# Decoder layer on one core: attention keys and values laid out by engines, and the program in one written-out order

**Trace summary.** One profiled execution on the slowest core, in us unless ns is written; L12 is line 12 of the kernel. 1 busy time (PEld: TensorE's weight loads), 2 busy tenths in 40 slices (PEclk: granted clock), 3 DMA queues, 4 the chain that ended last, 5 costly groups with the idle time before them and its releaser, 6 DMA issues.

```text
span 206.7 us, 5997 instructions
## 1 busy us (share of the span) xinstructions
PE 198.4 (96%) x2417; PEld 188.4 (91%) x2417; DVE 161.3 (78%) x407; ACT 134.7 (65%) x268; POOL 86.5 (42%) x174
## 2 busy tenths in 40 slices
PE   7799998999999999999999999999999999999992
PEld 5598788999999899999998999999989999999992
DVE  1879599679679797998794993744899999997764
ACT  3557847757857858579578564246897977556440
POOL 3495864091081081363010010104789466663420
PEclk9999999999999999999999999999999999999999
DMA  5977594111211212211211100000000011020112
GB/s 182 382 250 199 161 343 111 32 42 35 44 32 35 46 37 46 59 21 35 54 32 36 45 3 0 3 0 0 3 2 0 0 54 51 14 92 0 55 51 101
DMA packets 14204, 13.89 MB, mean 67 GB/s; under 512 B 1888, under 2 KB 12768, under 8 KB 14048
## 3 DMA queue, kind: packets, MB, share of 16 engines
q1 hardware_dynamic: 13888, 13.39, 22.4%
q10 hardware_dynamic: 288, 0.12, 0.3%
HBM read 7.34 MB, written 2.10 MB: 46 GB/s over the span
## 4 chain that ended last, share of the span: by engine, by line
PE 84%; DVE 8%; ACT 3%; DMA 2%; issue 1%; DVEq 1%; SPq 0%; ACTq 0%
PE g_bank L1206 16%; PE g_bank L1192 11%; PE u_bank L1192 8%; PE u_bank L1178 6%; PE u_bank L1240 6%; PE c_bank L1206 4%; PE c_bank L1288 4%; PE o_bank L1255 4%; PE g_bank L1255 4%; PE u_bank L1231 3%; PE u_bank L1206 3%; PE g_bank L1275 2%; DVE probs L815 2%; DVE rowmax L813 2%; PE o_bank L1206 2%; DMA wqkv_raw<-in_w_qkv_dram 2%
## 5 line engine op out<-in xcount | busy, mean ns | idle before, releaser
L300 POOL TENSOR_TENSOR ve<-mv,ln_eps 128x2 f32<-128x2 f32 x16 | 3.1, 195 | 78.5 <-DVE mv L790 78.5
L493 ACT ACTIVATE probs<-probs 128x512 f32<-128x512 f32 x32 | 20.2, 630 | 17.2 <-DVE probs L815 16.7
L815 DVE TENSOR_TENSOR probs<-u_bank,rowmax 128x512 f32<-128x512 f32 x32 | 22.1, 692 | 1.1
L813 DVE TENSOR_REDUCE rowmax<-u_bank 128x8 f32<-128x512 f32 x32 | 21.6, 676 | 0.9 <-PE u_bank L1231 0.9
L501 ACT ACTIVATE probsT<-u_bank 128x512 f32<-128x512 f32 x32 | 18.5, 596 | 4.7 <-PE u_bank L1240 4.7
L1240 PE MATMUL u_bank<-first_sb,probs 128*128 128x128 f32 x128 | 18.7, 275 | 1.2 <-ACT probs L493 1.2
L1240 PEld LDWEIGHTS u_bank<-first_sb,probs 128*128 128x128 f32 x128 | 14.4, 141 | 2.2 <-ACT probs L493 1.8
L787 DVE BATCH_NORM_STATS2 bn<-x_all 128x6 f32<-128x256 f32 x32 | 12.0, 417 | 4.8 <-DMA x_all<-in_x_dram 4.5
L497 ACT ACTIVATE u_bank<-mask_full 128x512 f32<-128x512 f32 x28 | 15.2, 614 | 0.0
L391 POOL TENSOR_TENSOR x_all<-x_all,wqkv_raw 128x512 f32<-128x512 f32 x7 | 9.3, 1336 | 11.5 <-DVE x_all L955 6.7
L1192 PE MATMUL g_bank<-hT_hi,wqkv_hi 128*128 128x256 f32 x64 | 11.5, 301 | 0.4 <-ACT hT_hi L470 0.3
(11 more groups left out here) (284 smaller groups left out, 615.6 us busy)
## 6 DMA issues: line engine op xcount, KB each, us to landing
v_pairs<-v_tok SPq DMA_DIRECT2D x32, 68.0 KB, 2.2
v_all<-in_ctx_dram SPq DMA_DIRECT2D x1, 2048.0 KB, 9.9
k_two<-kT SPq DMA_DIRECT2D x56, 32.0 KB, 2.0
out_dram<-x_all SPq DMA_DIRECT2D x7, 256.0 KB, 2.1
x_all<-in_x_dram SPq DMA_DIRECT2D x1, 1280.0 KB, 10.0
w_raw<-in_weights_dram SPq DMA_DIRECT2D x1, 1032.0 KB, 6.1
x_all<-in_x_dram SPq DMA_DIRECT2D x3, 256.0 KB, 4.7
wqkv_raw<-in_w_qkv_dram SPq DMA_DIRECT2D x3, 256.0 KB, 4.1
```

The lines of the kernel that those rows point to most:

```text
L493: act.activation(p[:, :, :, :], p[:, :, :, :], ACT.Exp, scale=ATT_SCALE).then_inc(exp_sb, 1)
L813: dve.tensor_reduce(rowmax[:, j, :], bank, AX_X, ALU.max).then_inc(max_sb, 1)
L815: dve.tensor_tensor(probs[j][:, :, :, :].rearrange("p u h k -> p (u h) k"), bank, rowmax[:, j, :].unsqueeze(2).broadcast_to([P, TPC * KT * ...
```

**Starting point.**

- time, median of 3: 208.52 us (208.39 to 208.57)
- time of the profiled execution: 208.48 us
- its span: 206.7 us
- TensorE busy: 198.4 us (96%), 2417 products
- VectorE busy: 161.3 us (78%)
- ScalarE busy: 134.7 us (65%)
- GpSimd busy: 86.5 us (42%)
- chain that ended last: TensorE 84%, VectorE 8%, ScalarE 3%, DMA 2%, issue 1%
- copies of keys and of values by DMA: 56 of 32 KB and 32 of 68 KB, about 2 us each to landing

**Task.**

```python
# block-causal attention: 16 heads of 16, windows of 64
qkv = ln(x) @ W_qkv + b_qkv
attn = softmax(where(causal, q @ k.T * SCALE, -inf))     # per head and window
x = x + (attn @ v) @ W_out + b_out
# cross retention: 2 heads of 128; ctx is key and value
Q, K, V = (per_head(t) @ Wh for t in (ln(x), ctx, ctx))
masked = (Q @ K.T / sqrt(128)) * Dn                      # Dn: decay mask
A = maximum(abs(masked.sum(axis=0)), 1)                  # summed over the batch
Y = group_ln(A @ V) * gn_gamma + gn_beta
x = x + (relu(ln(x) @ wg_w) * Y) @ wo_w
# feed-forward, top-2 gate over 8 experts that share one weight
h = ln(x)
x = x + relu(h @ W_up.T) @ W_down.T + sum(softmax(top2(h @ W_gate.T))) * (h @ W_expert)
```

**Modification.** Keys: ScalarE writes the key product times the parity (0 or 1 for a head) plus the bias times the parity straight into `k_two`, in two buffers used in turn. Values: VectorE adds the bias and writes each half of the partitions straight into `v_pairs`, also in two buffers. No DMA is left in the passes. Cross: the Gram matrix is multiplied with the context (plain fp32) rather than with the normed tokens (three rounded products); the fp32 normed tokens are kept for all chunks. The gate product takes two chunks at once (512 columns). All engines' lists are written out as one order, with keys, queries and values computed about a pass earlier than before. At the end the experts' output of the last chunk is added before the last down product, which is added and stored by halves. The load of the context is cut in two, the first half earlier.

```diff
             def k_out(c, bank):
-                act.wait_ge(k_ps, c + 1)
                 for k in range(KT):
-                    last = act.activation(kT[:, k, :], halves(bank)[:, k, :], ACT.Identity,
-                                          bias=bqk_sb[:, KT + k:KT + k + 1])
+                    for h in range(2):
+                        last = act.activation(k_two[c % 2][:, k, h, :], halves(bank)[:, k, :], ACT.Identity,
+                                              scale=parity[:, h:h + 1], bias=parity_bias[:, k, h:h + 1])
                 last.then_inc(k_sb, 1)
...
             def v_out(c, bank):
...
-                dve.tensor_tensor(v_tok[:, :, :, :, 0:DH].rearrange("p h t j d -> p h (t j) d"),
-                                  bank[:, :].rearrange("p (a h d) -> p h a d", h=2, d=DH),
-                                  bv_two[:, :].rearrange("p (a h d) -> p h a d", h=2, d=DH),
-                                  ALU.add).then_inc(vt_sb, 1)
+                for w in range(NW):
+                    rows = slice(WINDOW * w, WINDOW * (w + 1))
+                    for h in range(2):
+                        to = slice(WINDOW * h, WINDOW * (h + 1))
+                        last = dve.tensor_tensor(
+                            v_pairs[c % 2][to, :, w, h, :, 0:DH],
+                            bank[rows, :].rearrange("p (t j h d) -> p t j h d", t=TPC, h=2, d=DH)[:, :, :, h, :],
+                            bv_sb[rows, :].rearrange("p (j h d) -> p j h d", h=2, d=DH)[:, :, h, :]
+                            .unsqueeze(1).broadcast_to([WINDOW, TPC, PAIRS, DH]), ALU.add)
+                last.then_inc(vt_sb, 1)
...
+            def cross_keys(c, bank):
+                for h in range(KT):
+                    last = pe.matmul(bank[:, h * TOK:(h + 1) * TOK], gram_sb[:, h, :], v_all[:, c, h, :],
+                                     start=(h == 0), stop=True, skip_group_check=True)
+                last.then_inc(kp_ps, 1)
...
+            def gate_products(f, bank):
+                for wn, sn in ((0, 0), (1, 0), (0, 1)):
+                    for k in range(KT):
+                        last = pe.matmul(bank[:, :], wg[wn][:, k, f * P:(f + 1) * P], gp[sn][:, k, :],
+                                         start=(wn == sn == k == 0), stop=(sn == 1 and k == KT - 1),
+                                         skip_group_check=True)
+                last.then_inc(w_ps, 1)
...
+            features(((g_bank[1], 0), (o_bank, 0)), wqkv, D, hT, k_ps, (hT_lo, 1))
+            features(both(g_bank[0]), wqkv, 0, hT, q_ps)
...
+            scores(0)
+            pe.wait_ge(gram_sb_done, 1)
+            pe.wait_ge(ld_ctx0, 16)
+            cross_keys(0, g_bank[0])
+            pe.wait_ge(hnd_sb, 4)
+            turn(g_bank[1], hn, hT_ps)
             pe.wait_ge(wqkv_lo, 3)
             tokens(both(o_bank), hT, wqkv, D, 2 * D, v_ps)
...
+            features(both(o_bank), wup, 0, x2nT[0], up_ps)
+            pe.wait_ge(em_sb, 1)
+            features(both(u_bank[1]), wup, 0, x2nT[1], up_ps)
             pe.wait_ge(uT_hi, 7)
...
+            tokens(both(g_bank[0]), uT[0], wdn, D, 0, dn_ps, (uT_lo, 7))
+            pe.wait_ge(uT_lo, 8)
+            tokens([(u_bank[0], 0), (u_bank[3], 0)], uT[1], wdn, D, 0, dn_ps, of=(0,))
+            tokens([(u_bank[0], 0), (u_bank[3], 0)], uT[1], wdn, D, 0, dn_ps, of=(1,))
```

More of the change, by code:

```diff
@@ new lines, in _ @@
+            load_ctx(1, ld_ctx1)
+            sp.wait_ge(out_sb, 1)
+            store(0)
+            sp.wait_ge(out_sb, 2)
+            store(1)
+            sp.wait_ge(out_sb, 3)
+            store(2)
+            sp.wait_ge(out_sb, 4)
+            store(3)
+            sp.wait_ge(out_sb, 5)
+            store(4)
+            sp.wait_ge(out_sb, 6)
+            store(5)
+            sp.wait_ge(dn_sb, 7)
+            store(6)
+            sp.wait_ge(last_sb, 1)
+            store_half(0)
+            sp.wait_ge(last_sb, 2)
@@ new lines, in _ @@
+            clear_pairs(1)
+            pool.wait_ge(ld_const, 16)
+            pool.wait_ge(hnd_sb, 2)
+            add_bias(0)
+            pool.wait_ge(ag1, 4)
+            norm1(1)
+            pool.wait_ge(ag1, 6)
+            norm1(2)
+            pool.wait_ge(hT_ps, 2)
+            pool.wait_ge(ps1, 3)
+            pool.wait_ge(nm1, 1)
+            hn_out(2)
+            pool.wait_ge(ld_wag, 16)
+            split_wag(0)
+            pool.wait_ge(ld_w, 16)
+            split_later(0)
+            pool.wait_ge(ag1, 8)
@@ new lines, in _ @@
+            pool.wait_ge(hnp_sb, 2)
+            norm1(3)
+            split_later(1)
+            pool.wait_ge(hT_ps, 3)
+            pool.wait_ge(ps1, 4)
+            pool.wait_ge(nm1, 2)
+            hn_out(3)
+            pool.wait_ge(hnp_sb, 4)
+            pool.wait_ge(ag1, 10)
+            norm1(4)
+            split_later(2)
+            add_bias(1)
+            split_later(3)
+            split_wag(1)
+            pool.wait_ge(hT_ps, 4)
+            pool.wait_ge(ps1, 5)
+            pool.wait_ge(nm1, 3)
@@ new lines, in _ @@
+            hn_out(4)
+            add_bias(2)
+            split_later(4)
+            pool.wait_ge(ag2, 2)
+            norm2(0)
+            add_bias(3)
+            split_later(5)
+            pool.wait_ge(hnp_sb, 6)
+            norm1(5)
+            add_bias(4)
+            pool.wait_ge(hT_ps, 5)
+            pool.wait_ge(ps1, 6)
+            pool.wait_ge(nm1, 4)
+            hn_out(5)
+            pool.wait_ge(ag2, 4)
+            norm2(1)
+            pool.wait_ge(hnp_sb, 8)
+            add_bias(5)
@@ new lines, in _ @@
+            norm1(6)
+            pool.wait_ge(ag2, 6)
+            norm2(2)
+            pool.wait_ge(xf_sb, 2)
+            gp_hi(0)
+            pool.wait_ge(ps1, 7)
+            pool.wait_ge(nm1, 5)
+            hn_out(6)
+            pool.wait_ge(hnp_sb, 10)
+            add_bias(6)
+            pool.wait_ge(ag1, 16)
+            norm1(7)
+            pool.wait_ge(hT_ps, 7)
+            pool.wait_ge(ps1, 8)
+            pool.wait_ge(nm1, 6)
+            hn_out(7)
+            gp_lo(pool, 0, gpp_lo)
@@ L394, in _ @@
+            pool.wait_ge(hnp_sb, 12)
+            add_bias(7)
+            pool.wait_ge(ag2, 8)
+            norm2(3)
+            pool.wait_ge(xf_sb, 4)
+            gp_hi(1)
+            pool.wait_ge(gpp_hi, 2)
+            gp_lo(pool, 1, gpp_lo)
+            pool.wait_ge(ag2, 10)
+            norm2(4)
+            pool.wait_ge(ag2, 12)
+            norm2(5)
+            pool.wait_ge(ag2, 14)
             norm2(6)
+            pool.wait_ge(ag2, 16)
             norm2(7)
+            gp_hi(2)
@@ new lines, in _ @@
+            act.activation(gram_sb[:, :, :], halves(g_bank[1], KT * P), ACT.Copy).then_inc(gram_sb_done, 1)
+            act.wait_ge(sub_sb, 1)
+            exps(0)
+            act.wait_ge(kp_ps, 1)
+            copy_out(g_bank[0], kp[0], kp_sb)
+            act.wait_ge(sub_sb, 2)
+            exps(1)
+            act.wait_ge(v_ps, 1)
+            copy_out(g_bank[1], hT[0][:, :, :], hT_hi)
+            act.wait_ge(pT_ps, 1)
+            probsT_out(0)
+            act.wait_ge(sub_sb, 3)
+            exps(2)
@@ new lines, in _ @@
+            act.wait_ge(pT_ps, 2)
+            probsT_out(1)
+            act.wait_ge(pT_sb, 1)
+            lay_mask(0)
+            act.wait_ge(sub_sb, 4)
+            exps(3)
+            act.wait_ge(k_ps, 2)
+            k_out(1, g_bank[0])
+            act.wait_ge(pT_ps, 3)
+            probsT_out(2)
+            act.wait_ge(pT_ps, 4)
+            probsT_out(3)
+            act.wait_ge(pT_sb, 3)
+            lay_mask(2)
+            act.wait_ge(q_ps, 2)
+            q_out(1, o_bank)
+            act.wait_ge(pT_sb, 4)
@@ new lines, in _ @@
+            lay_mask(3)
+            act.wait_ge(vt_sb, 2)
+            lay_mask(1)
+            act.wait_ge(hT_ps, 3)
+            copy_out(g_bank[0], hT[0][:, :, :], hT_hi)
+            act.wait_ge(k_ps, 3)
+            k_out(2, g_bank[0])
+            act.wait_ge(sub_sb, 5)
+            exps(0)
+            act.wait_ge(sub_sb, 6)
+            exps(1)
+            act.wait_ge(q_ps, 3)
+            q_out(2, g_bank[1])
+            act.wait_ge(sub_sb, 7)
+            exps(2)
+            act.wait_ge(attT_ps, 1)
@@ new lines, in _ @@
+            copy_out(g_bank[0], attT[0][:, :, :], attT_hi)
+            act.wait_ge(pT_ps, 5)
+            probsT_out(0)
+            act.wait_ge(sub_sb, 8)
+            exps(3)
+            act.wait_ge(pT_ps, 6)
+            probsT_out(1)
+            act.wait_ge(pT_ps, 7)
+            probsT_out(2)
+            act.wait_ge(pT_ps, 8)
+            probsT_out(3)
+            copy_out(g_bank[1], kp[1], kp_sb)
+            act.wait_ge(pT_sb, 7)
+            lay_mask(2)
+            lay_mask(1)
+            act.wait_ge(pT_sb, 8)
@@ new lines, in _ @@
+            lay_mask(3)
+            act.wait_ge(x1_sb, 1)
+            lay_mask(0)
+            act.wait_ge(hT_ps, 4)
+            copy_out(g_bank[0], hT[0][:, :, :], hT_hi)
+            act.wait_ge(q_ps, 4)
```

(413 more changed lines are left out.)

1667 lines of the change are left out of this document (784 added, 883 removed).

**Estimate beforehand.** From about 36 us on, the prediction took TensorE's products to bound the kernel, so gains come from the two ends: 208.5 less 2 (start), 0.8 (end) and 0.7 (small waits) is about 205.0 us, range 201.5 to 209.5.

**Effect.** Slower: a run takes 0.67% more time than it did.

The kernel after takes 209.76 us (median of 6 runs, 209.57 to 211.19) against 208.53 us before; the ratio is 1.0067, with a 95% interval of 1.0044 to 1.0089. Forecast were 205.0 us and a range of 201.5 to 209.5: the change made the kernel slower, and the time lies just outside the range.

What follows compares the result with a forecast made beforehand.

Steps and rivals of the forecast that it cites:

- The sum of TensorE's products in the middle is about zero: From about 36 us on, cross-key products at about +1 us and paired gates at -0.5 to -1 us cancel on TensorE.
- The added 1 us for the cross keys: TensorE, seven chunks: key and cross-score products replace cross queries of 0.90 us, up to 0.2 us more each, about +1.
- the gain from the gates: TensorE's gate products in pairs keep their columns and halve their instructions, estimated at -0.5 to -1 us.
- ScalarE and VectorE have idle time in a pass, so their added work stays off the path: In the passes, ScalarE's added +0.94 us and VectorE's about +0.9 us fit into idle time; no term in the sum.
- the strongest way to the slower side: Added ScalarE and VectorE work lands in the seven-pass softmax loop: 6.3 us exposed, 211 us less the gains; slower 0.25.
- VectorE loses one subtraction to GpSimd: In a pass, one subtraction the size of the 686 ns add moves from VectorE to GpSimd; no term in the sum.
- The start gives 2 us: From 8.74 to 35.72 us, first scores ahead of values and earlier keys and queries win back about 2 us.
- The 3.6 us reckoned as loose: From 8.74 to 35.72 us, TensorE had some 23.4 us of products, leaving 3.6 us loose while VectorE's softmax was awaited.
- The end gives 0.8 us: At the end, the 0.48 us experts' sum moves ahead of the last product and the 0.65 us add is halved: -0.8 us.
- Small waits in the middle give 0.7 us: Small waits in the middle of the kernel may give 0.7 us.

**Why the prediction was wrong.**

The main cause of the measured outcome is one collision. The change hands the split of the normed tokens into a high and a low part to GpSimd for six of the eight chunks, in operations over two chunks at once; before, VectorE had subtracted the low part chunk by chunk. One of these splits (a copy of 1.04 us and a subtraction of 2.34 us) begins just ahead of VectorE's normalization of the last chunk. VectorE stood still until GpSimd was done, 3.5 us for 0.73 us of work, and TensorE, which had nothing else left to do in its order, waited 2.5 us. With the split held back until the normalization was done, and nothing else changed, the kernel took 206.97 us rather than 209.76: 2.79 us less, and 1.55 us faster than the kernel before. With the same two GpSimd operations added as useless work to the kernel before, beside the same normalization, the time rose from 208.52 to 210.99 us.

The page "SBUF — State Buffer" of the Trainium skill says, in its section "Who interferes with whom", that VectorE's second pair of SBUF ports is GpSimd's pair, that a VectorE instruction in a two-port mode, which `tensor_scalar` (the normalization) can enter, or a GpSimd instruction takes it for a whole instruction, and that the one that comes second "fully blocks". The trace agrees: the first normalization started 0.09 us after the copy and took 1.10 us, the second started within 0.02 us of the subtraction and took 2.50 us, and each ended 0.15 us after the GpSimd operation beside it. By the same section of the Trainium skill a VectorE instruction with at most one SBUF input outside the two-port modes does not contend; the trace agrees: the copy from PSUM that ran beside the split in its later place kept its 0.69 us.

Point by point:

- *The sum of TensorE's products in the middle is about zero.* This held to about 1 us, but by luck: both of its terms missed, in opposite directions. The added 1 us for the cross keys did not come: two key products took 0.86 to 1.13 us on the chain where the cross queries had taken 0.71 to 0.92, and the cross scores, 1.09 us in most passes, fell to 0.89. Nor did the gain from the gates: two products for two chunks took 1.38 to 1.59 us each, against 1.42 to 1.63 us a chunk before, so pairing saved nearly nothing where 0.5 to 1 us was estimated.
- *ScalarE and VectorE have idle time in a pass, so their added work stays off the path.* This missed by 1.6 us. The sizes were near (1.0 us a chunk more for VectorE where 0.9 was forecast, 1.3 us for ScalarE where 0.94 was), but the work was not all off the path. With half of the laying-out (the writes of keys and values into their attention layouts) left out in six chunks, which leaves about the work of the kernel before, and GpSimd's split held back, the kernel took 205.33 rather than 206.97 us: 1.64 us hung on 0.8 us of VectorE adds and 1.1 us of ScalarE writes a chunk. The prediction named this as the strongest way to the slower side; it is real, but with the full load in place and only the split held back the kernel is faster than before. Which of the two engines has the larger share was not tried.
- *VectorE loses one subtraction to GpSimd.* This is the step that failed. It was booked as relief, with no term for it in the sum, and it cost 2.8 us; when the work would run on GpSimd, and beside what, was not asked, although the kernel before already had such a collision (a normalization of 1.08 us beside a GpSimd subtraction at 93.8 us, where the fastest took 0.40).
- *The start gives 2 us.* It gave about 0.7. The 3.6 us reckoned as loose there were too many: from 8.74 to 35.72 us TensorE was busy 25.1 us in the profile, so 1.8 us were idle. The turn of chunk 1's last probabilities began at 35.01 instead of 35.72 us. The first key products began later, at 9.19 instead of 8.74 us, since GpSimd cleared the new value buffer beside VectorE's first normalization (1.38 us rather than 0.73). With the clearing moved ahead, chunk 0's bias moved back and GpSimd's split held back, the kernel took 206.51 us, against 206.97 with the split alone held back.
- *The end gives 0.8 us.* It gave more. From the first add behind the last product to the end of the span it was 3.8 us before (206.7 less 202.90) and 2.6 us after (208.1 less 205.53), 1.2 us less. Counted from the end of TensorE's last product it was 5.3 us before (206.7 less 201.41) and 2.6 us after (208.1 less 205.51), 2.7 us less, since the top-2 gate of the last chunk no longer stands behind that product. This is where the kernel gains once the collision is gone: TensorE's last product ended at 201.41 us before, at 205.51 us after, at 202.65 us with the split held back, and at 201.07 us with half of the laying-out left out as well.
- *Small waits in the middle give 0.7 us.* No row shows it. In the kernel before TensorE was idle for only 0.3 us between 35.72 and 201.41 us, and the 1.6 us that hang on ScalarE's and VectorE's added work outweigh that.

Of the 4.8 us between the forecast and the measured time, 2.8 are the collision and 1.6 the laying-out. The other misses (1.3 us too much for the start, 0.7 for the small waits, 1.9 too little for the end) about cancel, which is luck.

**What to carry to other kernels.**

Before work is moved from VectorE to GpSimd, or merged there into longer operations, look at what VectorE does at that moment between two SBUF tensors, and whether TensorE waits for it: a GpSimd operation in idle time is not free. The cure can be one wait that lets the short operation on the path go first. And count operations, not elements, when a layout step is split by partitions or parity: an add of a quarter of the elements took 421 ns where the whole took 686.

**What the runs showed of the hardware that was not expected.**

- A wait of 2.5 us of TensorE can cost more than itself, in some executions and not in others. Behind it the granted clock was 1.00 in the profiled execution of the kernel after, but 0.65 and 0.62 from 133 to 137 us with only GpSimd's clearing and bias at the start moved and with only half of the laying-out of keys and values done; the latter kernel's ten runs fell into two groups, 1.4 us apart, and one of the six runs of the kernel after took 211.19 us. With the useless work added to the kernel before, a wait of 2.2 us was followed by 0.62 from 137 to 141 us. With the wait gone, the clock stayed at 1.00 in that part of the kernel.
- Very short VectorE operations are held as well: a subtraction of 128x2 elements took 1.26 us at 194.5 us of the kernel after, beside GpSimd's addition of 1.30 us, where most others of its kind took 0.16. The chain ran through it, but TensorE stood idle for only 0.2 us behind it.
- ScalarE's read of a 128x256 product took 469 ns with a bias per partition, and 566 ns with a bias and a scale per partition into the two-parity layout.
